# Staging of six weight quarters, the split of conversion work and the making of 16-bit constants in a one-core cross-attention and mixture-of-experts kernel

**Profile.** One profiled execution on the slowest core, in us unless ns is written; L12 is line 12 of the kernel. 1 busy time (PEld: TensorE's weight loads), 2 busy tenths in 40 slices (PEclk: granted clock), 3 DMA queues, 4 the chain that ended last, 5 costly groups with the idle time before them and its releaser, 6 DMA issues.

```text
span 174.9 us, 5178 instructions
## 1 busy us (share of the span) xinstructions
PE 155.2 (89%) x1729; PEld 132.0 (75%) x1730; DVE 121.6 (69%) x303; ACT 119.5 (68%) x283; POOL 106.8 (61%) x158
## 2 busy tenths in 40 slices
PE   6879999988569999799988999999999999989940
PEld 1448975933169989698977798999999998978730
DVE  2488799888668879999997345365558657433694
ACT  3495957897648999999994377475665756458700
POOL 0089973599748989198996426644477486320830
PEclk9999999999969999999999999999999999999996
DMA  5999952198799759694807855676548754606706
GB/s 162 413 364 375 367 162 96 13 361 296 218 323 315 260 211 341 246 255 149 305 28 275 314 185 178 253 294 242 186 190 315 272 226 167 240 3 212 273 4 240
DMA packets 20501, 40.80 MB, mean 233 GB/s; under 512 B 2581, under 2 KB 11263, under 8 KB 20482
## 3 DMA queue, kind: packets, MB, share of 16 engines
q1 hardware_dynamic: 17664, 34.24, 55.1%
q0 software_dynamic: 1936, 4.73, 8.2%
q10 hardware_dynamic: 882, 1.58, 2.4%
HBM read 24.79 MB, written 4.60 MB: 168 GB/s over the span
## 4 chain that ended last, share of the span: by engine, by line
PE 38%; POOL 23%; issue 13%; DMA 10%; DVE 9%; ACT 3%; SPq 2%; DVEq 1%; POOLq 0%
POOL w_lo L446 14%; PE bank L1406 5%; PE bank L1419 5%; PE bank L1415 5%; PE bank L1416 5%; PE bank L1408 5%; PE bank L1407 5%; DMA w_hi<-y_table 3%; DMA xs<-in_x 3%; DMA probT<-x_table,gidx 3%; POOL probT L474 3%; POOL y_table L493 2%; POOL probT L459 2%; PE bank L1282 2%; DVE stage L1203 2%
## 5 line engine op out<-in xcount | busy, mean ns | idle before, releaser
L687 ACT ACTIVATE bank<-bank,b1T 128x128 f32<-128x128 f32 x152 | 42.2, 342 | 27.3 <-PE bank L1408 24.2
L1419 PE MATMUL bank<-w_hi,lnT 128*128 (+1 forms) x152 | 41.4, 273 | 0.0
L1415 PE MATMUL bank<-w_hi,cf 128*128 (+1 forms) x152 | 41.4, 273 | 0.0
L1416 PE MATMUL bank<-w_lo,cf 128*128 (+1 forms) x152 | 41.4, 273 | 0.0
L446 POOL TENSOR_TENSOR w_lo<-stage,w_hi 128x256 bf16<-128x256 f32 x48 | 37.6, 817 | 0.4
L1038 DVE TENSOR_TENSOR lnT<-bank,cf 128x512 bf16<-128x512 f32 x38 | 26.1, 688 | 15.6 <-ACT cf L694 14.5
L574 ACT ACTIVATE w_hi<-stage 128x1024 f16<-128x1024 f32 x28 | 28.8, 1049 | 4.8 <-DMA stage<-in_w 4.8
L1406 PE MATMUL bank<-cfT,stage 128*128 128x128 f16 x176 | 30.7, 219 | 1.1 <-issue 0.8
L1407 PE MATMUL bank<-cfT,stage 128*128 128x128 bf16 x176 | 30.7, 219 | 0.0
L1408 PE MATMUL bank<-cfT,stage 128*128 128x128 f16 x176 | 30.7, 219 | 0.0
L1406 PE MATMUL bank<-cfT,w_hi 128*128 128x128 f16 x128 | 23.5, 225 | 3.5 <-DVE lnT L1038 1.5
(11 more groups left out here) (220 smaller groups left out, 328.1 us busy)
## 6 DMA issues: line engine op xcount, KB each, us to landing
stage<-in_w SPq DMA_DIRECT2D x32, 512.0 KB, 4.8
stage<-w_hi SPq DMA_DIRECT2D x11, 512.0 KB
stage<-w_lo SPq DMA_DIRECT2D x11, 512.0 KB
xs<-in_x SPq DMA_DIRECT2D x2, 512.0 KB, 5.4
stage<-y_table SPq DMA_DIRECT2D x4, 256.0 KB, 3.4
w_hi<-y_table SPq DMA_DIRECT2D x4, 256.0 KB, 5.2
out<-stage SPq DMA_DIRECT2D x4, 256.0 KB, 2.1
cfT<-in_ctx_turned ACTq DMA_DIRECT2D x2, 256.0 KB, 4.1
```

Source lines behind the costliest of these rows:

```text
L687: last = nc.scalar.activation(h, h, ACT.Gelu, bias=bias)
L1415: mm(o, h_hi[:, u, c, :], w2_hi[:, ex, 1, c, :], start=(c == 0), stop=False)
L1416: mm(o, h_hi[:, u, c, :], w2_lo[:, ex, 1, c, :], start=False, stop=False)
L1419: last = mm(o, h_lo[:, u, c, :], w2_hi[:, ex, 1, c, :], start=False, stop=(c == HC - 1))
```

**Timings so far.**

| | us |
|---|---|
| median of 3 runs (range) | 177.07 (176.49 to 178.77) |
| the profiled execution's own time | 176.78 |
| its span | 174.9 |
| TensorE busy | 155.2 |
| VectorE, ScalarE, GpSimd busy | 121.6, 119.5, 106.8 |

**Reference program.**

```python
def reference(x, ctx, g_xattn, g_ffn, Wq, bq, Wk, bk, rw1, rw2, w1, b1, w2, b2):
    q, k = ctx @ Wq.T + bq, ctx @ Wk.T + bk            # x (4, 256, 256), ctx (4, 256, 128)
    attention = softmax(q @ k.T)
    x = x + tanh(g_xattn) * (layernorm(x) mixed by attention over tokens)
    n = layernorm(x)
    probs = softmax(gelu(n @ rw1) @ rw2)               # router, 8 experts
    wgt, idx = top_k(probs, 2)
    for e in range(8):                                 # w1 (8, 256, 1024), w2 (8, 1024, 256), all f32
        Ye = gelu(n @ w1[e] + b1[e]) @ w2[e] + b2[e]   # a token that chose e
        Ce = gelu(b1[e]) @ w2[e] + b2[e]               # a token that did not
        out += active * wgt[k] * where(idx[k] == e, Ye, Ce)
    return x + tanh(g_ffn) * out
```

**Change tried.** Quarters 6 to 11 are no longer loaded into `stage` but into homes of late quarters, two homes of 2 KB for one quarter in f32: 6 to 9 into homes 24 to 31 of `w_lo`, 10 and 11 into homes 26 to 29 of `w_hi`. So SP issues twelve loads without a wait. Quarters 12 to 17 wait for the parts of quarter q - 12, later ones for q - 6 as before; quarter 18 and not 16 waits for the first gather. A conversion into a home of 24 or later first waits for the low parts of 0 to 11 (`homes_free`).

The conversions are dealt anew: GpSimd makes quarter 7 whole, between its first and its second `token_low`, and the lows of 8 and 9 ahead of the gathers; VectorE makes the low of 6 behind those of 4 and 5; ScalarE makes the high of 6 behind its first `token_high`, and the highs of 14 to 17 ahead of the first gelu, so none stands behind the first half and one behind the third. GpSimd makes the five constants that are casts, first of all, as soon as `cst` has landed; VectorE makes the sixth (`col0`) by two memsets at its start.

```diff
+        late = [w[:, q:q + 2, :].rearrange("p a n -> p (a n)").bitcast(F32)
+                for w, q in ((w_lo, 24), (w_lo, 26), (w_lo, 28), (w_lo, 30), (w_hi, 26), (w_hi, 28))]
+        FIRST_LATE_HOME = 24
+        def staged(q):
+            return late[q - RING] if RING <= q < 2 * RING else stage[:, q % RING, :]
...
-        DVE_QUARTERS = (4, 5, 9, 10, 11, 12, 13, 15, 17, 18, 19, 21, 22, 24, 25, 26, 28, 29, 30, 31)
-        POOL_HIGHS = (0, 1, 2, 3)
+        DVE_QUARTERS = (4, 5, 6, 10, 11, 12, 13, 15, 17, 18, 19, 21, 22, 24, 25, 26, 28, 29, 30, 31)
+        POOL_HIGHS = (0, 1, 2, 3, 7)
+        def loaded_w(q):
+            if RING <= q < 2 * RING:
+                return in_late[q - RING], 16
+            return in_w[q % RING], 16 * (q // RING + (q < RING))
+        def homes_free(engine, q):
+            if q >= FIRST_LATE_HOME:
+                wait_weights(engine, 2 * RING - 1)
...
             for q in range(QUARTERS):
-                if q >= RING:
-                    sp.wait_ge(*high_done(q - RING))
-                    sp.wait_ge(*low_done(q - RING))
-                if q == 16:
+                if q >= 2 * RING:
+                    before = q - RING if q >= 3 * RING else q - 2 * RING
+                    sp.wait_ge(*high_done(before))
+                    sp.wait_ge(*low_done(before))
+                if q == 18:
                     sp.wait_ge(gathered[0], 16)
...
+            wait(in_cst, 16)
+            nc.gpsimd.tensor_copy(ident16[:, :], ident)
+            nc.gpsimd.tensor_copy(identb[:, :], ident)
+            nc.gpsimd.tensor_copy(upper16[:, :], cst[:, C_UP:C_UP + P])
+            nc.gpsimd.tensor_copy(iota16[:, :], cst[:, C_IOTA:C_IOTA + P])
+            nc.gpsimd.tensor_copy(dumb[:, :], dcode).then_inc(small_ready, 1)
             own(0, 4)
-            for b in range(4):
+            token_low(0)
+            own(7, 8)
+            for b in range(1, 4):
                 token_low(b)
-            lows(6, 9)
+            lows(8, 10)
...
-            high(6, 9)
             send(0)
-            high(9, 10)
             send(1)
+            high(8, 10)
+            send(2)
             high(10, 11)
-            send(2)
             send(3)
-            high(11, 12)
+            high(11, 14)
...
-            high(12, 16)
+            high(14, 18)
...
-            at_half = (16, 17, 18, 20, 21, 22, 23, 24, 25, 27, 28, 29, 30, 31, 32, 32, 32)
+            at_half = (18, 18, 19, 20, 21, 22, 23, 24, 25, 27, 28, 29, 30, 31, 32, 32, 32)
...
+            nc.vector.memset(col0[:, :], 0.0).then_inc(v_step, 1)
+            dve.wait_ge(v_step, 1)
+            nc.vector.memset(col0[:, 0:1], 1.0).then_inc(small_ready, 1)
...
-            dve.wait_ge(in_cst, 16)
-            nc.vector.tensor_copy(ident16[:, :], ident)
...
+            dve.wait_ge(small_ready, 2)
             low(4)
             low(5)
+            low(6)
...
-            low(9)
             low(10)
+            low(11)
             xT_copy(0, 0)
-            low(11)
             low(12)
```

More of the change, by code:

```diff
@@ L235, in flamingo_moe_kernel @@
         in_w = [sem(f"in_w{r}") for r in range(RING)]
+        in_late = [sem(f"in_late{r}") for r in range(RING)]
         hi_ready, lo_pool, lo_dve = sem("hi_ready"), sem("lo_pool"), sem("lo_dve")
@@ L371, in _ @@
                     src = w1[e, P * half:P * half + P, :]
-                    dst = stage[:, q % RING, :]
+                    dst = staged(q)
                 else:
                     src = w2[e, HID // 2 * half:HID // 2 * (half + 1), :].rearrange("(c p) n -> p c n", p=P)
-                    dst = stage[:, q % RING, :].rearrange("p (c n) -> p c n", n=D)
-                sp.dma_start(dst, src).then_inc(in_w[q % RING], 16)
+                    dst = staged(q).rearrange("p (c n) -> p c n", n=D)
+                sp.dma_start(dst, src).then_inc(loaded_w(q)[0], 16)
                 if q < 2:
@@ L444, in lows @@
                     wait(*high_done(q))
+                    homes_free(pool, q)
                     for n in range(0, QW, PIECE):
-                        last = nc.gpsimd.tensor_tensor(out=w_lo[:, q, n:n + PIECE], in0=stage[:, q % RING, n:n + PIECE],
+                        last = nc.gpsimd.tensor_tensor(out=w_lo[:, q, n:n + PIECE], in0=staged(q)[:, n:n + PIECE],
                                                        in1=w_hi[:, q, n:n + PIECE], op=ALU.subtract)
@@ L451, in own @@
                 for q in range(a, b):
-                    wait(in_w[q % RING], 16 * (q // RING + 1))
-                    nc.gpsimd.tensor_copy(w_hi[:, q, :], stage[:, q % RING, :]).then_inc(hi_pool, 1)
+                    wait(*loaded_w(q))
+                    nc.gpsimd.tensor_copy(w_hi[:, q, :], staged(q)).then_inc(hi_pool, 1)
                     lows(q, q + 1)
@@ L572, in high @@
                 for q in range(a, b):
-                    act.wait_ge(in_w[q % RING], 16 * (q // RING + 1))
-                    nc.scalar.activation(w_hi[:, q, :], stage[:, q % RING, :], ACT.Copy).then_inc(hi_ready, 1)
+                    act.wait_ge(*loaded_w(q))
+                    homes_free(act, q)
+                    nc.scalar.activation(w_hi[:, q, :], staged(q), ACT.Copy).then_inc(hi_ready, 1)
             act.wait_ge(zero_ready, 1)
@@ L656, in _ @@
             token_high(0)
+            high(6, 7)
             xnT_copy(1)
@@ L765, in low @@
                 dve.wait_ge(*high_done(q))
-                nc.vector.tensor_tensor(out=w_lo[:, q, :], in0=stage[:, q % RING, :], in1=w_hi[:, q, :],
+                homes_free(dve, q)
+                nc.vector.tensor_tensor(out=w_lo[:, q, :], in0=staged(q), in1=w_hi[:, q, :],
                                         op=ALU.subtract).then_inc(lo_dve, 1)
@@ L1342, in _ @@
             router_logits(3)
-            pe.wait_ge(small_ready, 1)
+            pe.wait_ge(small_ready, 2)
             keep_busy(12, 0, filler)
```

7 lines of the change are left out of this document (1 added, 6 removed).

**After the run.** Faster: a run takes 1.4% less time than it did.

The changed kernel took 174.42 us (median of 4 runs, 174.0 to 175.56) beside 177.33 us for the kernel before (4 runs): ratio 0.9856, 95% interval 0.9814 to 0.9899. Timed again with five rounds it took 174.11 beside 177.27, ratio 0.9847 (0.9803 to 0.9892). It is faster by about 3 us, less than 2%. A ratio is estimated over all runs of a comparison and need not be the quotient of the two medians; executions in which the chip was in a slower state are in neither. The profiled execution took 174.21 us with a span of 172.4, 2.5 us under the span of before.

The account below looks back on a forecast made before the run. The prediction took the time as block 0's start plus static-block stalls plus an unchanged part; gains of 2.5 (gather), 1.1 (clock) and 0.2 (static blocks), 3.8 in all, took 176.78 to 173.0 us, range 171.3 to 175.8.

Parts of the forecast that it names:

- The most likely case: Whole kernel: gather near 2.9 us, clock kept, small rest; 3.8 us gained, own range 172.2 to 174.2, chance 0.60.
- GpSimd ahead of the gathers: Before the first gather: two quarters of lows instead of three, 2.53 us less; quarter 7 fits in an idle hole.
- VectorE's third low: Before the router's choice: low of 6 costs 0 with 0.15 us to spare, upper bound 1.2; GpSimd pays.
- The constants: GpSimd's start: casts of 0.2 to 0.3 us each, 1.2 in all, absorbed by idleness at cost 0.
- The gather: First gather: starts at 43.6, 0.56 us earlier, takes 2.9 instead of 4.8 without loads in flight; gain 2.5.
- The clock: TensorE at block 0: less idleness keeps the granted clock up; gain 1.1 us, 0 if it falls.
- The static blocks: Behind the first gelu: fewer conversions in the way, late loads giving some back; gain 0.2 us, from 0 to 1.3.
- The rival of a slow gather: First gather: the 4.8 us are its own; only 0.56 won, time 176.2, or 175.1 with clock kept; chance 0.20.
- ScalarE standing for quarter 6: Head: the high of 6 waits for its load and delays the router's path; slower, 180.5 us at worst named; chance 0.05.
- The lead: Static blocks: VectorE and ScalarE use their lead, stall at 73.70 shrinks by 1.3; 5.0 us gained, 171.7; chance 0.15.

Follow-up runs that it names:

- e2_pool_after_low6: Changed kernel plus one wait: GpSimd's third token part first waits for VectorE's low of quarter 6; 173.98 us, ratio 0.9814 to the kernel before.
- e8_constants_only: Kernel before with only the constants made as in the change (five casts on GpSimd, the sixth by VectorE memsets); 176.21 us beside 177.07, ratio 0.9949.
- e5_spare_at_index: Changed kernel with two unread 512 KB loads issued beside the first gather, when the first index is written; 176.43 us, ratio 0.9963 to the kernel before.
- e1_loads_only: Kernel before with only the early unwaited loads and quarter 18 gated by the first gather, conversions and constants as before; 174.23 us, ratio 0.9826.
- e4_before_filler: Kernel before with 27 instead of 14 filler matmuls, keeping TensorE busy until the first gather lands; 176.97 us beside 177.34, ratio 0.9974.
- e6_low14_first: Changed kernel with GpSimd's low of quarter 14 ahead of the fifth and sixth gather instead of behind them; 173.23 us (3 runs), ratio 0.982 to the kernel before.
- e7_both_edits: Changed kernel with GpSimd's third token part waiting for VectorE's low of 6, and the low of 14 ahead of the fifth gather; 172.85 us, ratio 0.9752.
- e3_spare_loads: Changed kernel with two unread 512 KB loads in the branch of quarter 18, issued only after the first gather; 179.51 us, ratio 1.0114 to the kernel before.
- e9_low21_gpsimd: Kernel of e7_both_edits with the low of quarter 21 moved from VectorE to GpSimd; 174.10 us, ratio 0.9837 to the kernel before.

**Why the prediction came out as it did.**

The forecast was 173.0 us and the measurement 174.42, inside the range of 171.3 to 175.8. The most likely case was the right mechanism: 3.8 us were forecast and 2.9 measured by the medians, 2.5 in the profile. The median lies just above that case's own range, 172.2 to 174.2; it is the wider range, made to hold the rivals too, that takes it in. Faster by over 2% had been given 0.55 and within 2% 0.41; the time fell within 2%, so the chances leaned to the wrong side of that line, chiefly by the error in one term.

*GpSimd ahead of the gathers: right.* Quarter 7 fits in the hole (26.66 to 30.32, forecast 30.4), GpSimd is through at 41.93 (forecast 42.0).

*VectorE's third low: wrong, and the largest miss.* The step was "cost 0 with 0.15 us to spare", and "GpSimd pays". From 1.76 us lost in 1.93 of overlap it followed that the two engines shut each other out, but the sum let only one of them lose. GpSimd's third token part got in between VectorE's second and third low, and the third waited for it: 2.18 instead of 1.18. From the start of the lows to the choice went 4.37 us (31.44 to 35.81) where 3.53 were forecast, 0.84 more. Less the 0.17 that were to spare and with 0.22 of a later head this put the choice off by 0.89, and the gather was issued at 44.52 where 43.6 was forecast. e2_pool_after_low6 shows it by taking the overlap away. The rule of the Trainium skill quoted in the prediction ("SBUF — State Buffer", "Who interferes with whom") says itself that whichever instruction comes first holds out the other, on either side. The upper bound named in that step, a low's whole 1.2 us, was nearer to the 0.89 than the 0 that went into the sum. The 0.25 us "for the wake-up" had no row behind it; here 0.28 go from the end of gidx (44.24) to the gather.

*The constants: right in size,* 0.29 each against 0.2 to 0.3, and absorbed. Their use was undervalued: alone they give 0.5% (e8_constants_only), where VectorE's lows start 0.74 earlier against GpSimd's token parts.

*The gather: right.* 2.96 us against 2.9 forecast; e5_spare_at_index and e1_loads_only confirm the reason. The row at 100 us was called a quiet place with no share beside it; the DMA share was 0.31 from issue to landing there, so the reading held. The gain was 1.5 us and not 2.5, because of the later issue alone.

*The clock: right where it acts* (1.1 us in block 0's first half), but as a term of its own it was too simple: in the kernel before it is worth about 0.4 and hardly over 1 (e4_before_filler). In the changed kernel nearly all that is won up to block 1 lasts. e1_loads_only keeps nearly as much with the old deal of conversions, so it is the early loads that do this; which of them, no run tells.

*The static blocks: wrong sign.* 0.2 was to be gained; 0.4 was lost in block 3 and 0.2 of it came back by block 9's turned tokens (96.43, before 99.03). The step had named both loads, 18 and 20; ScalarE waited 1.10 and 0.94 for them, and e6_low14_first takes the stall in block 3 away with the second. The step allowed too little for them: the range of the term, 0 to 1.3, had no negative side although the same sentence listed what speaks for one. The stall at block 4 stayed at 1.27, as forecast.

*The sum by what was measured.* 1.5 (gather) + 1.1 (clock in the first half) + 0.15 (from the turned tokens to the first matmul with w1, 1.00 instead of 1.15) gives 2.8 at block 1's tokens; minus 0.4, plus 0.2, minus 0.1 in the tail makes 2.5. The rival of a slow gather was refuted, and so was that of ScalarE standing for quarter 6: its high ran at 25.38 without a wait. The lead was not worth more either: the stall of 1.27 did not shrink.

**What to carry to other kernels.**

A gather on the path is worth keeping other loads away from (2.96 us here, 4.7 beside two loads): issue bulk loads before it or gate them behind it, and find the room for that in buffers that are still empty. Where VectorE and GpSimd both work on operands in SBUF, work out the overlap for both of them, and order them by a wait rather than let the first come decide. When one bound is moved, look in the profile for the releases that hang on it; here the late loads behind the gather and one VectorE instruction ahead of it cost 1.3 us of the 4.4 that e7_both_edits wins.

**What was not expected of the hardware.**

The granted clock fell after 4.46 us of idle TensorE (e3_spare_loads), 3.03 (before), 2.38 (e5_spare_at_index) and 2.07 (e9_low21_gpsimd), and stayed up after 2.16 (e8_constants_only), 1.27 and 1.17. It fell behind a gap shorter than one that it outlasted, so the length of the gap alone doesn't decide; what else does, these runs don't settle.

The head takes up to 1.24 us more or less between profiles (anchor at 30.37 in e4_before_filler, 31.61 in e1_loads_only), more than most edits here are worth; without an anchor the spans would have misled. Only part of this is the landing of the inputs: TensorE's first two f32 matmuls start at 4.14 and 4.40 in these two, but the pair then takes 1.22 us in the one and 2.05 in the other. Why, no run tells.
